# One more of four slots weighed by ScalarE instead of VectorE, in the second group of each step

### What is the reference?

```python
q = (xn @ Wq + bq).reshape(n, H, DH)
k = (xn @ Wk + bk).reshape(n, H, DH)
v = (xn @ Wv + bv).reshape(n, H, DH)
ep = ef @ We + be
scores = jnp.einsum('ehd,ehd->eh', q[dst], k[src] + ep[:, None, :]) * scale
scores = scores * ew[:, None]
m = jax.ops.segment_max(scores, dst, num_segments=n)
ex = jnp.exp(scores - m[dst])
s = jax.ops.segment_sum(ex, dst, num_segments=n)
attn = ex / s[dst]
out = jax.ops.segment_sum(attn[:, :, None] * v[src], dst, num_segments=n)
out = out.reshape(n, D) @ Wo + bo
```

### What was edited?

In the group with c % 4 == 1, ScalarE weighs slots 0, 1 and 2, VectorE slot 3 alone. In the other groups nothing changes. ScalarE does the extra slot in the group of its queue with g == 2, between the copy of the fade and slot 2. TensorE waits for as many slots as ScalarE has then done.

```diff
-WEIGHED_BY_SCALAR = 2
+BY_SCALAR = (2, 3, 2, 2)
...
-        def values(c, a, step=1):
+        def values(c, slots):
 
-            return ring[:, c % RING, a::step, D:KV].rearrange("p a (h d) -> p a h d", h=H)
+            return ring[:, c % RING, slots, D:KV].rearrange("p a (h d) -> p a h d", h=H)
+
+        def weighed_by_scalar(it, c):
+
+            return step_of(it, c) * sum(BY_SCALAR) + sum(BY_SCALAR[:c % GROUPS])
+
+        def vector_slots(c):
+
+            n = BY_SCALAR[c % GROUPS]
+            return slice(1, GROUP, 2) if n == 2 else slice(n, GROUP)
+
+        def scalar_slots(c):
+
+            n = BY_SCALAR[c % GROUPS]
+            return (0, 2) if n == 2 else range(n)
...
             def weigh_slot(it, c, a):
 
-                if not live(it, c):
+                if not live(it, c) or a not in scalar_slots(c):
                     return
                 hold(act, (s_in[c % RING], visits(it, c, RING) * 16 * GROUP), (s_ex, step_of(it, c) + 1))
                 for h in range(H):
-                    part = values(c, a)[:, 0, h, :]
+                    part = values(c, slice(a, a + 1))[:, 0, h, :]
                     last = mv(part, part, scale=terms(c)[:, a, h:h + 1])
                 last.then_inc(s_wa, 1)
...
                     place_onehots(it, c - HOT_LAG)
                     if chain:
                         place_fade(it, c - GROUPS)
+                    weigh_slot(it, c - WEIGH_LAG, 1)
                     weigh_slot(it, c - WEIGH_LAG, 2)
                 if g == 3:
                     weigh_slot(it, c - WEIGH_LAG, 0)
...
                 need(pe, s_wv, number(it, c) + 1)
-                need(pe, s_wa, (number(it, c) + 1) * WEIGHED_BY_SCALAR)
+                need(pe, s_wa, weighed_by_scalar(it, c + 1))
                 need(pe, s_acc, (number(it, c) - 1) * GROUP_ITEMS + i + 1)
...
                 need(dve, s_ex, step_of(it, c) + 1)
-                v.tensor_tensor(values(c, 1, 2), values(c, 1, 2),
-                                terms(c)[:, 1::2, :].unsqueeze(3).to_broadcast([P, GROUP // 2, H, DH + 1]),
+                own = values(c, vector_slots(c))
+                v.tensor_tensor(own, own, terms(c)[:, vector_slots(c), :].unsqueeze(3)
+                                .to_broadcast([P, GROUP - BY_SCALAR[c % GROUPS], H, DH + 1]),
                                 ALU.mult).then_inc(s_wv, 1)
```

### Where does the old version spend its time?

The page is one execution under the profiler, slowest core; times in us unless marked ns, Lnnn a source line. Parts: engine busy times, 40 slices in busy tenths (PEclk is TensorE's granted clock), DMA queues, the critical chain, the costliest instruction groups (busy, mean ns, idle before and its releaser), DMA issues. The chain is left out here.

```text
span 1961.2 us, 38350 instructions
## 1 busy us (share of the span) xinstructions
PE 1681.5 (86%) x9470; PEld 1269.0 (65%) x9470; DVE 1678.9 (86%) x3059; ACT 1192.9 (61%) x4658; POOL 1065.0 (54%) x1137
## 2 busy tenths in 40 slices
PE   6996788888888888888888888888886899999998
PEld 4554566666666666666666666666664788888886
DVE  6794899999999999999999999999994566666663
ACT  4662577777777777777777777777876122222221
POOL 4765766667666666666667666666650222222211
PEclk9997899999999999999999999999998899999999
DMA  6326888888777888887888877788861011110110
GB/s 208 112 92 201 241 234 243 234 224 238 228 231 230 229 234 235 233 235 227 230 230 244 232 231 231 224 233 230 236 198 59 22 33 33 33 31 24 33 33 27
DMA packets 192984, 341.12 MB, mean 174 GB/s; under 512 B 29480, under 2 KB 115254, under 8 KB 192774
## 3 DMA queue, kind: packets, MB, share of 16 engines
q0 software_dynamic: 70960, 235.73, 42.0%
q1 hardware_dynamic: 120277, 101.75, 16.8%
q10 hardware_dynamic: 1536, 1.21, 0.2%
HBM read 317.56 MB, written 21.02 MB: 173 GB/s over the span
## 5 line engine op out<-in xcount | busy, mean ns | idle before, releaser
L655 POOL DMA_INDIRECT sb_r_ring<-kv_table,sb_src_item x880 | 860.9, 978 | 426.5 <-issue 231.8
L701 ACT ACTIVATE sb_r_ring<-sb_r_ring,sb_r_tmp 128x33 f32<-128x33 f32 x3520 | 783.0, 310 | 6.2
L994 PE MATMUL ps<-sb_r_ring,sb_r_tmp 128*128 128x264 f32 x1760 | 506.2, 412 | 19.6 <-DVE sb_r_q L1428 15.1
L958 PE MATMUL ps<-sb_r_q,sb_r_tmp 128*128 x2640 | 359.9, 289 | 48.1 <-DVE sb_r_tmp L1323 42.0
L994 PEld LDWEIGHTS ps<-sb_r_ring,sb_r_tmp 128*128 128x128 f32 x1760 | 310.3, 196 | 62.5 <-issue 29.6
L958 PEld LDWEIGHTS ps<-sb_r_q,sb_r_tmp 128*128 128x128 bf16 x2640 | 259.9, 103 | 138.5 <-issue 82.1
L701 ACT ACTIVATE sb_r_tmp<-ps 1x256 f32<-1x256 f32 (+1 forms) x385 | 174.2, 452 | 241.6 <-PE ps L1002 115.9
L871 ACT ACTIVATE sb_r_ring<-ps,sb_cols 128x256 f32<-128x256 f32 x200 | 94.9, 474 | 343.2 <-PE ps L1104 343.2
L1331 DVE TENSOR_TENSOR sb_r_ring<-sb_r_ring,ps 128x1024 f32<-128x1024 f32 x220 | 267.3, 1215 | 17.2 <-DMA sb_r_ring<-kv_table,sb_src_item 17.2
L1341 DVE TENSOR_TENSOR sb_r_ring<-sb_r_ring,ps 128x1024 f32<-128x1024 f32 x220 | 266.6, 1212 | 0.0
L1349 DVE TENSOR_REDUCE sb_r_tmp<-sb_r_ring 128x32 f32<-128x1024 f32 x220 | 266.5, 1211 | 0.0
(11 more groups left out here) (143 smaller groups left out, 1758.1 us busy)
## 6 DMA issues: line engine op xcount, KB each, us to landing
sb_r_tmp<-rel_table SPq DMA_DIRECT2D x110, 256.0 KB, 5.1
sb_r_tmp<-in_ef SPq DMA_DIRECT2D x440, 64.0 KB
sb_r_ring<-kv_table,sb_src_item POOLq DMA_INDIRECT x880
kv_table<-sb_r_ring SPq DMA_DIRECT2D x50, 260.0 KB, 2.1
sb_r_tmp<-flag_table SPq DMA_DIRECT2D x55, 128.0 KB, 5.8
sb_r_ring<-in_x SPq DMA_DIRECT2D x5, 1280.0 KB, 9.6
sb_r_ring<-in_x SPq DMA_DIRECT2D x25, 256.0 KB, 2.9
out<-sb_r_ring SPq DMA_DIRECT2D x25, 256.0 KB, 2.2
```

The source lines that it names most:

```text
L655: pool.indirect_dma_start(out=ring[:, c % RING, a, :], out_offset=None, in_=kv_table, in_offset=bass.IndirectOffsetOnAxis(ap=src_item[:, j ...
L701: return nc.scalar.activation(out, in_, ACT.Copy, **kw)
L958: last = mm(queries_ps(c)[:, a, :], hotT[:, c % RING, a, :], part_of(blocks[c % 2 * GROUP_ITEMS + a // HALVES], part), start=(part == 0), ...
L994: last = mm(bank(6 + i, ROW), hot32[:, c % 2, a, :], ring[:, c % RING, a, D:KV], start=(half == 0), stop=(half == HALVES - 1))
```

### How fast was the old version?

| | value |
|---|---|
| median of 3 runs | 1963.7 us (1961.03 to 1963.79) |
| the profiled execution | 1962.83 us, its span 1961.2 us |
| busy over the span: PE, DVE, ACT, POOL | 1681.5, 1678.9, 1192.9, 1065.0 us |
| weighing by ScalarE, 3520 activations | 783.0 us, 310 ns each |
| weighing by VectorE, 220 instructions | 154.1 us, 700 ns each |

### Faster or slower?

Slower: a run takes 0.99% more time than it did.

The changed kernel took 1985.14 us (median of 4 runs, 1977.49 to 1986.21) against 1963.6 us before (median of 4): a ratio of 1.0099, 95% interval 1.0087 to 1.0112, so 1.0% slower. The profiled execution took 1986.21 us, its span is 1984.6 us.

What follows compares the result with a forecast made beforehand. VectorE was taken to set the pace of the edge stage: 0.28 us a step over 55 steps, 15.4 us at most, cut to 0.17 us a step, 9.4 us, for late lines. From 1963.6 us that gave 1954.3 us, range 1948 to 1963.

Steps and rivals of the forecast that it cites:

- VectorE sets the pace, and its relief is worth up to 15.4 us: Edge stage: VectorE, busy 98.6 to 98.9%, loses about 0.28 us a step by weighing one slot less; 55 steps.
- ScalarE has the time, and the copy of the line just fits: ScalarE's queue: about 1.75 us more a step fits its 1.69 us wait; line copied about 914.76, VectorE scans 914.84.
- lines that come late at full clock: Steps whose line copy would come about 0.3 us late lose their gain; mean gain 0.17 us a step instead of 0.28.
- The rival of the prediction: Later copy of the line on the path in nearly every step, 0.1 us each, about 1969 us; slower given 0.10.
- TensorE's sum of the third group waits, and its slack hides it: TensorE's sum of the third group (910.52) must wait for a slot ending at 910.5; its own slack hides that.

### Why was the prediction wrong?

**VectorE sets the pace, and its relief is worth up to 15.4 us.** The first half is right, the second is sized too small. With VectorE's part of the change alone (one slot of the second group left unweighed) the kernel took 1945.6 us, against 1964.0: 18.4 us. The weighing gave 0.27 us a step, as estimated from the 701 and 421 ns; the rest came from shorter scalings and comparisons, 0.04 us a step each, for a reason that no run shows.

**ScalarE has the time, and the copy of the line just fits.** This step failed. Two of ScalarE's copies in each step matter here, first that of the fade and later that of the line of scores that VectorE scans. The estimate laid 24 activations, the one-hots and one slot, 7.70 us, behind the copy of the fade and found the line ready 0.08 us before VectorE needs it. That length was not too short: the copy of the line started 7.46 us behind that of the fade. What was wrong was to take the copy of the fade as standing still against VectorE. In the steps compared, VectorE's scaling of the scores came 6.93 us behind it before the change and 5.98 us after. So VectorE waits 0.48 us at the scans in each step. From the start of the multiply ahead of the scans to the scans it is 0.53 us longer than before, twice the 0.27 us that the shorter weighing gives, and a step takes 23.89 us instead of 23.56.

**The main cause: what used up ScalarE's slack is TensorE's clock.** In 53 of 54 steps of the changed kernel TensorE was granted 1.2 GHz instead of 2.4 for 3.4 us (a low stretch), in 50 of them over the whole gather of queries of the second group, which took 2.74 us instead of 1.51. ScalarE had to wait 1.06 us for the one-hots of that group, and from its exponentials to the weighing behind those one-hots it took 3.95 us instead of 2.79. Half of the steps of the kernel before held such a stretch too, and with VectorE's part alone steps that follow one took 23.22 us and others 23.24: ScalarE then waits enough ahead of the copy of the line to make it up. With eight more activations it doesn't. The proof is the changed kernel with eleven matmuls of constants in TensorE's waits of the first group. Its mean granted clock between 600 and 1000 us was 1.00 instead of 0.92 to 0.93, 6 of 54 steps held a low stretch, the scaling came 6.63 us behind the copy of the fade, and the kernel took 1951.07 us instead of 1985.14. The five steps in it that follow a low stretch are 0.74 us longer than their like. The same matmuls do nothing for the kernel before (1964.71 against 1964.03 us). That at full clock the change would be a gain is thus shown, 13 us. The 1954.3 us of the prediction lie near that by luck: it took 6 us off its gain for lines that come late at full clock, from a relief that it had 3 us too small. And it didn't ask what TensorE's clock would do; on the kernel as it stands the gain isn't had.

The Trainium skill, "TensorE: Matmul & The Clock Gate", section "A second HAM failure mode: psum-queue depth-cycling", describes a kernel whose TensorE is idle for short moments between groups of matmuls, often enough that its clock goes to and fro between the two levels, paid for between the bursts. This case agrees on the clock: no single wait of TensorE between 600 and 1200 us is longer than 1.4 us, and the clock falls once a step. The price was paid elsewhere here, by ScalarE as it waited for the one-hots.

**The rival of the prediction** (the copy of the line on the path in nearly every step, 0.1 us a step, 1969 us) named the place where the time was lost, but sized it at a third, since a step grew by 0.33 us, and it didn't have the clock that makes the copy so late. ScalarE's part alone (eight more activations, VectorE as before) took 1980.56 us, and 1968.03 us with TensorE's waits filled. So of its 16.5 us about 12.5 hang on the clock. About 4 us remain, and the trace of that run puts them at the low stretches that are left: the ten steps that follow one are 0.45 us longer than their like, the others take 23.41 us in the median, and those of the kernel before 23.44.

**TensorE's sum of the third group waits, and its slack hides it.** It waits longer than thought, 1.0 us in 24 steps of 25 instead of none. With TensorE's waits filled it still waits 0.5 us a step, and the kernel is fast. So it doesn't hold VectorE by itself; whether it helps to bring on the low clock is open.

**What stays open.** Why the low stretch comes at the same place of nearly every step. It isn't that TensorE idles more in the first group: in the nine microseconds behind the scaling of the scores it is idle for 2.47 us on the mean before the change and 2.45 us after. Its waits there have moved. The one ahead of the transpose of the line, 1.0 us a step, is gone, since TensorE now comes to it late from the sum of the third group; the ones for the ends of the line and the carries have grown (0.57 us instead of 0.08, 0.99 instead of 0.90), as the line is copied late. Lateness and low clock may well feed each other. That filling the waits of the first group ends both is shown; the circle itself is argued.

### What carries over to other kernels?

Before moving work to an engine with idle time, find which of its waits are slack and which are round trips that it can't shorten, and ask what else that slack absorbs: here it absorbed a drop of another engine's clock. Where TensorE is granted less than its full clock in part of the steps at no cost, a change elsewhere can turn the same drop into a cost in every step; read the granted clock of the stage, and where in the step it falls. A few matmuls without use in a wait that is there anyway can be a cheap test of whether the clock is at fault, but the place matters: the same eleven in the third group, ahead of the matmul that ScalarE's copy of the fade waits for, made the changed kernel slower, 1992.32 us. They held ScalarE up themselves, and VectorE waited 0.67 us a step at the scans.

### What did the runs show that was not expected?

The mean step (23.89 us) and the distance between low stretches (23.9 us from start to start, from 313 to 1484 us of the trace of the changed kernel without a miss) were equal: step and clock ran in time with each other. In the kernel before, low stretches were also mostly 23.9 us apart where they came in succession, but its steps were shorter (23.44 us in the median), so that the stretches wandered through the step, from about 6 to 9 us behind the scaling, and then left out one or more. That may be why the four runs of the changed kernel lie apart by 8.7 us, where those of before lie within 2.8: the one of 1977.49 us had a mean granted clock of 0.941, the three of 1984.66 to 1986.21 us one of 0.934 or 0.935.

The gather shows both levels of the clock cleanly. Its twelve matmuls of 256 columns each start 0.213 us apart in the low stretch and 0.109 us apart at full clock once they run; the first three at full clock are 0.12 us apart, and so the gather as a whole takes 2.74 us instead of 1.51, not quite twice as long. The Trainium skill, "TensorE: Matmul & The Clock Gate", section "Wait — 56ns, not 53.3ns?", gives the columns divided by 1.2 GHz from start to start at the low level, and divided by 2.4 GHz plus about 2.5 ns at the high one. For 256 columns that would be 213 and 109 ns, an estimate from that page, and the traces agree.
